# The dense features' share of the first dense layer, computed once for three batches ahead of the main loop

## The diff under test

In the main loop, `dense_first` keeps its four products with `sum01`; the four with the 16 dense features are left in it for the last batch alone. For the first three batches these are made once, ahead of the first tile, in the place of the four `warm_up` products: four products of 384 columns into four PSUM banks, from which ScalarE copies them with the bias to `from_dense` in SBUF. VectorE adds `from_dense` to the finished `top` bank in one operation of 128x512 per batch and writes `hid1`, and ScalarE's relu works on `hid1` in one operation in place of four. The places of the second and third dense layer move back (2,16 to 3,7 and 3,3 to 3,12, of places counted from the batch's last tile). To make room, `sum01` and `sum2` have one buffer each in place of two, `keep01` two slots in place of three, and `ids` and `dense` lie in the staging space; `dense_last` is one DMA more.

```diff
-WARM_PRODUCTS, KEEP_WARM_PRODUCTS = 4, 3
+KEEP_WARM_PRODUCTS = 3
-KEEP01_SLOTS, KEEP2_SLOTS = 3, 2
+KEEP01_SLOTS, KEEP2_SLOTS = 2, 2
-MLP_AT = ((2, 12), (2, 16), (3, 3))
-MLP_RELU_AT = ((2, 16), (3, 2), (3, 8))
+MLP_AT = ((2, 12), (3, 7), (3, 12))
+ADD_AT = (3, 2)
+MLP_RELU_AT = ((3, 4), (3, 11), (3, 16))
...
+        ids = stage_all[:, 71, :].bitcast(I32)
+        dense = stage_all[0:DENSE, 56:56 + BATCH // P, :].rearrange("p k n -> p (k n)")
+        dense_last = sb("dense_last", [DENSE, P])
+        from_dense = sb("from_dense", [P, HID1 // P, BATCH - P])
...
+        def from_dense_to(m):
+            return (h[2], top, y[1], y[2])[m][:, 0:BATCH - P]
...
             def dense_relu(bt, layer):
+                if layer == 0 and bt < BT - 1:
+                    act.wait_ge(s_added, bt + 1)
+                    act.activation(hid1[:, :, :], hid1[:, :, :], ACT.Relu).then_inc(s_hid[0], HID1 // P)
+                    return
...
+            for m in range(HID1 // P):
+                act.wait_ge(s_from_dense, m + 1)
+                act.activation(from_dense[:, m, :], from_dense_to(m), ACT.Identity,
+                               bias=bt1[:, m:m + 1]).then_inc(s_from_dense_copied, 1)
...
             def sum_kept01(t):
-                if t >= 2 * TPB:
-                    dve.wait_ge(s_top[0], t // TPB - 1)
+                if t >= TPB:
+                    dve.wait_ge(s_first, t // TPB)
...
             def sum_kept2(t):
-                if t >= 2 * TPB:
-                    dve.wait_ge(s_top[0], t // TPB - 1)
+                if t >= TPB:
+                    dve.wait_ge(s_top[0], t // TPB)
...
+            def add_from_dense(bt):
+                dve.wait_ge(s_top[0], bt + 1)
+                dve.wait_ge(s_from_dense_copied, HID1 // P)
+                if bt:
+                    dve.wait_ge(s_top[1], bt)
+                dve.tensor_tensor(hid1[:, :, :], top[:, :].rearrange("p (m n) -> p m n", n=P),
+                                  from_dense[:, :, bt * P:(bt + 1) * P], ALU.add).then_inc(s_added, 1)
...
             def dense_first(bt):
                 for m in range(HID1 // P):
-                    pe.matmul(top_of(bt, 0, m), wt1[:, 0, m * P:(m + 1) * P], sum01[:, bt % 2, :],
-                              start=m == 0 or (m == 1 and bt == BT - 1), stop=False)
-                for m in range(HID1 // P):
-                    pe.matmul(top_of(bt, 0, m), wt1_dense[:, m * P:(m + 1) * P], dense[:, bt * P:(bt + 1) * P],
-                              start=False, stop=False)
+                    step = pe.matmul(top_of(bt, 0, m), wt1[:, 0, m * P:(m + 1) * P], sum01[:, :],
+                                     start=m == 0 or (m == 1 and bt == BT - 1), stop=False)
+                step.then_inc(s_first, 1)
+                if bt == BT - 1:
+                    for m in range(HID1 // P):
+                        pe.matmul(top_of(bt, 0, m), wt1_dense[:, m * P:(m + 1) * P], dense_last[:, :],
+                                  start=False, stop=False)
...
-            pe.wait_ge(s_dense_weights, 16 * 7)
+            pe.wait_ge(s_dense_weights, 16 * 8)
             pe.wait_ge(s_xx, 64)
-            warm_up(WARM_PRODUCTS)
+            for m in range(HID1 // P):
+                pe.matmul(from_dense_to(m), wt1_dense[:, m * P:(m + 1) * P], dense[:, 0:BATCH - P],
+                          start=True, stop=True).then_inc(s_from_dense, 1)
```

More of the change, by code:

```diff
@@ L186, in cin_tower @@
         xx = nc.dram_tensor("xx", (TILES, ROWS, N), F32).ap()
-        ids = sb("ids", [P, P], I32)
         base = sb("base", [P, 1], I32)
@@ L213, in cin_tower @@
         bt2 = sb("bt2", [P, HID2 // P])
-        dense = sb("dense", [DENSE, BATCH])
-        sum01 = sb("sum01", [P, 2, P])
-        sum2 = sb("sum2", [P, 2, P])
+        dense_last = sb("dense_last", [DENSE, P])
+        from_dense = sb("from_dense", [P, HID1 // P, BATCH - P])
+        sum01 = sb("sum01", [P, P])
+        sum2 = sb("sum2", [P, P])
         hid1 = sb("hid1", [P, HID1 // P, P])
@@ L258, in cin_tower @@
         s_hid_dve = sem("s_hid_dve")
+        s_from_dense = sem("s_from_dense")
+        s_from_dense_copied = sem("s_from_dense_copied")
+        s_added = sem("s_added")
+        s_first = sem("s_first")
         s_row = sem("s_row")
@@ L337, in load_windows @@
                              rows_of(t, LC * k, (N, P), (1, LC * N))).then_inc(s_xb[t % 2][k], 16)
-            sp.dma_start(ids[:, :], t_["ids"]).then_inc(s_ids, 16)
+            sp.dma_start(ids, t_["ids"]).then_inc(s_ids, 16)
             sp.dma_start(base[:, :], t_["base"]).then_inc(s_ids, 16)
@@ L349, in _ @@
                              (wt3[:, :], t_["wt3"]), (bt1[:, :], t_["bt1"]), (bt2[:, :], t_["bt2"]),
-                             (dense[:, :], t_["dense"])):
+                             (dense_last[:, :], t_["dense_last"]), (dense, t_["dense"])):
                 sp.dma_start(dst, src).then_inc(s_dense_weights, 16)
@@ L392, in _ @@
             pool.wait_ge(s_ids, 32)
-            pool.tensor_tensor(idx[:, :], ids[:, :], base[:, :].broadcast_to([P, P]), ALU.add).then_inc(s_idx, 1)
+            pool.tensor_tensor(idx[:, :], ids, base[:, :].broadcast_to([P, P]), ALU.add).then_inc(s_idx, 1)
             pool.wait_ge(s_idx, 1)
@@ L457, in _ @@
             act.activation(w_rest[:, :], stage_rest[:, 0, :], ACT.Copy).then_inc(s_w_hi, 1)
-            act.wait_ge(s_dense_weights, 16 * 7)
+            act.wait_ge(s_dense_weights, 16 * 8)
             act.wait_ge(s_xg[0], 16 * GATHERS)
@@ L518, in sum_kept01 @@
                 dve.wait_ge(s_keep[1], t + 1)
-                if t >= 2 * TPB:
-                    dve.wait_ge(s_top[0], t // TPB - 1)
-                dve.tensor_reduce(sum01[:, t // TPB % 2, TB * (t % TPB):TB * (t % TPB + 1)],
+                if t >= TPB:
+                    dve.wait_ge(s_first, t // TPB)
+                dve.tensor_reduce(sum01[:, TB * (t % TPB):TB * (t % TPB + 1)],
                                   keep01[:, t % KEEP01_SLOTS, :].rearrange("p (b e) -> p b e", e=E), AX_X,
@@ L526, in sum_kept2 @@
                 dve.wait_ge(s_keep[2], t + 1)
-                if t >= 2 * TPB:
-                    dve.wait_ge(s_top[0], t // TPB - 1)
-                dve.tensor_reduce(sum2[:, t // TPB % 2, TB * (t % TPB):TB * (t % TPB + 1)],
+                if t >= TPB:
+                    dve.wait_ge(s_top[0], t // TPB)
+                dve.tensor_reduce(sum2[:, TB * (t % TPB):TB * (t % TPB + 1)],
                                   keep2[:, t % KEEP2_SLOTS, :].rearrange("p (b e) -> p b e", e=E), AX_X,
                                   ALU.add).then_inc(s_sum2, 1)
+            def add_from_dense(bt):
[5 more added lines that the diff above has]
+                                  from_dense[:, :, bt * P:(bt + 1) * P], ALU.add).then_inc(s_added, 1)
             def dense_relu(layer):
@@ L567, in _ @@
                     subtract_rest(t)
+                if (bt := batch_due(ADD_AT, r, place)) is not None and bt < BT - 1:
+                    add_from_dense(bt)
                 if (t := tile_due(SUM01_AT, r, place)) is not None:
@@ L639, in dense_products @@
                     for m in range(HID1 // P):
-                        step = pe.matmul(top_of(bt, 0, m), wt1[:, 1, m * P:(m + 1) * P], sum2[:, bt % 2, :], start=False,
+                        step = pe.matmul(top_of(bt, 0, m), wt1[:, 1, m * P:(m + 1) * P], sum2[:, :], start=False,
                                          stop=m == HID1 // P - 1 or (m == 2 and bt == BT - 1))
@@ L661, in dense_products, with warm_up @@
                 step.then_inc(s_top[layer], 1)
-            def warm_up(count):
-                for _ in range(count):
+            def warm_up():
+                for _ in range(KEEP_WARM_PRODUCTS):
                     pe.matmul(top[:, :], w_whole[:, 0, 0, :], w_whole[:, 0:2, :, :].rearrange("p g c n -> p (g c n)"),
@@ L681, in _ @@
                     if t == 0:
-                        warm_up(KEEP_WARM_PRODUCTS)
+                        warm_up()
                 if (bt := dense_first_due(r, place)) is not None:
@@ L750 @@
         "dense": give("dense", a["dense_ctx"].T),
+        "dense_last": give("dense_last", a["dense_ctx"].T[:, BATCH - P:]),
     }
```

## The computation

```
e = stack([tbl_f[ids[:, f]] for f in range(32)], axis=1)      # 512 x 32 x 16
x0 = h = e
for i in range(3):                                             # cross layers, 128 outputs each
    z = (x0[:, :, None, :] * h[:, None, :, :]).reshape(B, F * G, E)
    y = relu(einsum('oc,bce->boe', W[i], z) + b[i])
    x_keep, h = (y[:, :64], y[:, 64:]) if i < 2 else (y, y)
    xs.append(x_keep)
z = sum(concatenate(xs, axis=1), axis=2)                       # 512 x 256
h = concatenate([z, dense_ctx], axis=1)                        # dense_ctx: 512 x 16
h = relu(h @ W_top1 + b_top1)                                  # 272 x 512
h = relu(h @ W_top2 + b_top2)                                  # 512 x 256
y = h @ W_top3                                                 # 256 x 1
```

## Baseline

| | before |
|---|---|
| median of three executions | 514.44 us |
| the profiled execution's own time | 516.33 us |
| its span in the profile | 514.5 us |
| TensorE (PE) busy | 480.1 us, 93% |
| VectorE (DVE) busy | 450.5 us, 88% |
| GpSimd (POOL) busy | 403.3 us, 78% |
| ScalarE (ACT) busy | 260.9 us, 51% |
| mean granted TensorE clock | 0.993 of full speed |

### Profiler output for the unedited kernel

One profiled execution on the slowest core, in us unless ns is written; L12 is line 12 of the kernel. 1 busy time (PEld: TensorE's weight loads), 2 busy tenths in 40 slices (PEclk: granted clock), 3 DMA queues, 4 the chain that ended last, 5 costly groups with the idle time before them and its releaser, 6 DMA issues.

```text
span 514.5 us, 5149 instructions
## 1 busy us (share of the span) xinstructions
PE 480.1 (93%) x1678; PEld 303.4 (59%) x1678; DVE 450.5 (88%) x412; ACT 260.9 (51%) x316; POOL 403.3 (78%) x241
## 2 busy tenths in 40 slices
PE   0487799999999999999999999999999999999996
PEld 0133466566666667566666667566666667566664
DVE  0476799999999898899999998899999999996991
ACT  0141456465655546564545636554554647554541
POOL 5877299999999897898989798898989584654740
PEclk9998989999999999999999999999999999999999
DMA  7587967765758475756656565756656564250000
GB/s 268 187 282 252 397 219 299 230 251 177 285 148 316 128 235 181 271 194 221 246 168 216 181 231 194 240 212 203 225 154 243 214 236 164 95 232 0 0 2 0
DMA packets 35757, 102.86 MB, mean 200 GB/s; under 512 B 6001, under 2 KB 18545, under 8 KB 27410
## 3 DMA queue, kind: packets, MB, share of 16 engines
q1 hardware_dynamic: 31138, 100.78, 54.3%
q0 software_dynamic: 4096, 1.06, 2.6%
q10 hardware_dynamic: 496, 0.69, 0.4%
HBM read 97.26 MB, written 5.24 MB: 199 GB/s over the span
## 4 chain that ended last, share of the span: by engine, by line
PE 87%; POOL 5%; DMA 4%; issue 2%; SPq 1%; ACT 1%; DVE 0%; DVEq 0%
PE y L595 40%; PE y L588 14%; PE y L607 14%; PE y L589 14%; POOL xg L382 5%; DMA xb<-xx 2%; DMA xg<-in_table,idx 1%; PE top L646 1%; PE top L624 1%; PE top L640 1%; PE y L613 1%; PE top L621 1%; DMA xx<-xg 0%; DMA base<-in_base 0%; PE top L659 0%
## 5 line engine op out<-in xcount | busy, mean ns | idle before, releaser
L389 POOL TENSOR_TENSOR zl<-z,zh 128x1024 fp32r<-128x1024 f32 x108 | 258.4, 2401 | 67.9 <-ACT zh L412 66.7
L498 DVE TENSOR_TENSOR z<-xb,h 128x1024 f32<-128x1024 f32 x209 | 247.8, 1212 | 7.7 <-ACT h L435 5.5
L595 PE MATMUL y<-z,w_whole 128*128 128x512 f32 x512 | 241.8, 599 | 5.6 <-DVE z L498 4.8
L412 ACT ACTIVATE zh<-z 128x1024 fp32r<-128x1024 f32 x113 | 119.6, 1059 | 140.1 <-DVE z L498 132.7
L382 POOL DMA_INDIRECT xg<-in_table,idx x128 | 144.3, 1127 | 28.3 <-issue 27.0
L595 PEld LDWEIGHTS y<-z,w_whole 128*128 128x128 f32 x512 | 96.8, 191 | 86.7 <-issue 72.5
L588 PE MATMUL y<-zh,w_hi 128*128 128x512 f32 x320 | 131.8, 412 | 4.2 <-ACT zh L412 4.2
L607 PE MATMUL y<-zl,w_hi 128*128 128x512 f32 x320 | 133.9, 508 | 0.0
L589 PE MATMUL y<-zh,w_lo 128*128 128x512 f32 x320 | 125.4, 392 | 0.0
L607 PEld LDWEIGHTS y<-zl,w_hi 128*128 128x128 f32 x320 | 60.6, 189 | 49.8 <-issue 42.6
L588 PEld LDWEIGHTS y<-zh,w_hi 128*128 128x128 f32 x320 | 60.1, 188 | 24.0 <-issue 6.5
(11 more groups left out here) (48 smaller groups left out, 122.1 us busy)
## 6 DMA issues: line engine op xcount, KB each, us to landing
xb<-xx SPq DMA_DIRECT2D x64, 1024.0 KB, 6.6
xs<-xx SPq DMA_DIRECT2D x31, 512.0 KB, 5.4
xy<-xx SPq DMA_DIRECT2D x32, 256.0 KB, 5.2
xx<-xg SPq DMA_DIRECT2D x31, 128.0 KB
xg<-in_table,idx POOLq DMA_INDIRECT x128, 4.0
z<-in_w_split SPq DMA_DIRECT2D x1, 1280.0 KB, 7.1
wt<-in_wt SPq DMA_DIRECT2D x2, 512.0 KB, 8.8
xx<-xg SPq DMA_DIRECT2D x31, 32.0 KB
```

Of the source, the lines that this page charges most:

```text
L389: pool.tensor_tensor(zl_of(layer, t, g), z_of(layer, t, g), zh_of(layer, t, g).bitcast(F32), ALU.subtract).then_inc(s_zl_pool, 1)
L412: act.activation(zh_of(layer, t, g), z_of(layer, t, g), ACT.Copy).then_inc(s_zh, 1)
L498: dve.tensor_tensor(z_of(layer, t, g), many, one.unsqueeze(1).broadcast_to([P, GC, N]), ALU.mult).then_inc(s_z, 1)
L595: step = pe.matmul(acc, w_whole[:, n, j, :], zs[:, j, :], start=opens and j == 0, stop=ends and j == GC - 1)
```

## Expected

The prediction took TensorE to bound the kernel where the change acts: 514.4 us less 3.2 for three groups gave 511.2, plus 0.3 for VectorE's small waits, so 511.5 us, with a range of 509.7 to 513.9.

## Timing with the edit

The edit saved 0.59% of the run time.

The changed kernel takes 510.8 us (median of 11 executions, 509.6 to 513.11) against 514.44 us (11 executions, 512.47 to 516.41). The medians lie 3.6 us apart; the ratio on record with the result is 0.9941 with a 95% interval of 0.9923 to 0.9959, which is 3.0 us less (2.1 to 4.0). The profiled execution took 512.19 us, with a span of 510.4.

A forecast was written before the change was run, and what follows sets the result against it.

The forecast's parts named there:

- TensorE sets the pace of the loop: Between 60 and 450 us TensorE is busy 387.6 of 390 us at full clock, so work leaving its queue shortens the kernel.
- The price of a group, 1.08 us: In the loop, one group of four dense-feature products on TensorE costs 1.08 us; three removed groups save 3.2 us.
- the added 0.3 us for VectorE's waits: Allowance of 0.3 us put on the 511.2 us sum for small waits of VectorE.
- VectorE's additions are free: Three 128x512 additions of 0.68 us, 2.0 us in all, leave VectorE at about 377 of 387 us, under TensorE.
- The forecast's way to a slower kernel: VectorE loses its lead at each addition and TensorE starves some 2 us each: 517.2 us; chance of slower 0.08.
- The fewer buffers and the later places cost nothing: Fewer buffers for the sums leave more than nine places between writer and reader, taken as no wait.
- The start changes by nothing: Ahead of the loop, the first real product still waits for z, whose data come by DMA; change in time: nothing.
- were to end a microsecond sooner than the old: At the start, the new products with 384 columns in place of 512 should end about a microsecond sooner.
- a lower clock that falls into time ruled by the gathers: At the start, a lower clock would fall mostly into time in which the chain hangs on the gathers.

## Review

### Why the prediction was right, and where a step of it was off

**The main cause.** The change is faster because TensorE, which has no idle time between 100 and 450 us, has 12 products fewer to make there, for 1.28 us per batch of four. The way from tile 1 to tile 15 is measured between the moments at which ScalarE takes the layer-2 result of each. With these products alone left out of the kernel before, it took 385.43 us; the changed kernel took 385.41 and the kernel before 389.29. With the products alone put back into the changed kernel it took 389.31 us, at a ratio to the kernel before of 0.9993 (0.9975 to 1.0011). The forecast time was 511.5 us, in a range of 509.7 to 513.9, and the measured one 510.8.

**TensorE sets the pace of the loop.** This held: from 60 to 450 us it is busy 387.6 of 390 us before and 387.4 after. On the page of the kernel before it is at 90% or more from the sixth of the 40 slices on, about 64 us, and not from the fifth.

**The price of a group, 1.08 us, was too small.** The prediction read it as the distance from the group's first start, 169.90 us, to the next product's, 170.98. What a group of 16-row products costs in the loop is 1.28 us: the interval between tiles that holds it fell from 29.93 to 28.65. The other 0.2 us lie outside the stretch that was read. The group ahead of it took 0.98 us until the dense one started, and 0.81 us with the dense one gone; the first product behind it took 0.34 us until its successor, and 0.32 with the group gone. Some 0.4 us of the 1.28 is the price of going from products of 128 rows to products of 16 and back: with 128 rows in weights and columns of the same four products the interval was 29.55 us, and within either group the starts were 0.11 us apart, so the extra time lies at the changes. So the sum should have been 3 x 1.28 = 3.9 us in place of 3.2 and the added 0.3 us for VectorE's waits nothing; both errors made the gain too small. The measured difference of 3.0 us (2.1 to 4.0) holds 3.9, 3.2 and the forecast 2.9 alike, and only the trace tells them apart.

The Trainium skill ("TensorE: Matmul & The Clock Gate", Part 2, "Step-by-step: what each phase is for") says that the engine pulls weight loads ahead of running products when their row groups do not conflict or when the load goes to the background buffer. The trace agrees between loads of one form: at 168.69 us a load starts 0.23 us ahead of its product. At the two changes between 128 and 16 rows no load was pulled ahead of its product. The Trainium skill says in the same step that the number of rows does not matter for a load's time; a load took 187 ns with 16 rows and 191 ns with 128 here, which agrees with it.

**VectorE's additions are free.** This held. The three took 2.0 us at 681 ns each and waited for nothing. Made four times over, 6.3 us more, they lengthened the way from tile 1 to tile 15 by 1.3 us, all in the third batch. The forecast's way to a slower kernel was that VectorE loses its lead at each addition and TensorE starves. With the additions made four times TensorE did wait, 0.69 us, in one batch of the three; with single additions it had no idle time from 100 to 450 us.

**The fewer buffers and the later places cost nothing.** This held: with the products put back and all of this in place, the way from tile 1 to tile 15 was 0.02 us from that of the kernel before. The dense layers' work after `dense_first` takes 58.94 us with its two tiles, 58.95 before.

**The start changes by nothing: right in the sum, wrong in its terms.** The new products, with 384 columns in place of 512, were to end a microsecond sooner than the old. They ended a microsecond later, near 26.4 us in place of 25.4. They had begun 0.7 us later, at 20.99, and took 5.4 us. The forecast had set out from 4.09 us for the old ones, from 21.28 us on; that row holds seven of their eight instructions, and the eight took 5.1 us from 20.30. Behind them tile 0's first eight matmul instructions took 6.17 us in place of 3.96, and until about 32 us they ran at the lower of TensorE's two speeds (0.85 us from start to start, later 0.43), so that tile 0's result `h` came at 33.49 us in place of 30.51. In two other runs with the same new products, which began 1.4 and 1.6 us earlier, it came at 30.75 and 31.19 us. The prediction allowed for a lower clock that falls into time ruled by the gathers, and that part was right: in both kernels VectorE waits for the same load behind the gathers, until 60.62 and 60.54 us. How much time there was to spare was not forecast. With four 128x512 products put in front, `h` came at 35.08 us, and in that trace VectorE did not wait for the load any more: the late first tile had become the limit. Its time was still 510.17 us, and its tile 1 came within 0.4 us of the traces in which the load landed early, so the time to spare had only just run out.

### What to carry to other kernels

Where TensorE is full, each small product taken out of the loop is worth its price there, and that price is best read from the distance between two like points of the loop with and without the group, not from the first start of the group to the next: here the second gave 1.08 us and the first 1.28. Four products with 16 rows between products with 128 cost 1.28 us here and the same four with 128 rows 0.9, so it pays to gather such products in one place where time is free. A slower start is harmless as long as a DMA chain that the change does not touch ends later: look for the first instruction of both traces that waits for it, and compare from there. If no instruction waits for it any more, the time to spare is used up.

### What the runs showed of the hardware

- In these traces products with weights of 16 rows did not raise TensorE's clock and did not hold it. In the changed kernel TensorE was busy 5.44 of the 5.5 us from 21 us on with them, and the eight 128x512 instructions behind ran at the lower level of 1.2 GHz until about 32 us, 0.85 us from start to start, so that the eight took 6.17 us; in the two other runs that start the same way they took 5.44 and 6.03 us. In a run whose warm-up of 6.7 us with 128-row weights had raised the clock, so that four 16-row instructions took 1.45 us in place of 2.76, the granted clock fell to 0.51 right behind them, from 29.7 to 33.0 us, and the eight instructions took 5.40 us. In the kernel with the products alone left out, where 128-row products stand ahead of them too, they took 3.70 us at 1.00. The Trainium skill ("TensorE: Matmul & The Clock Gate", Part 1, "What's actually happening") says that the default state is throttled and activity releases it. The traces agree: in the kernel before the first 128x512 instructions start 0.85 us apart, and from about 23 us on 0.43. Behind 5.4 us of 16-row products the lower level was still there.
- The profile's granted clock can read 1.00 where the products run at the lower speed: for 27 to 30 us of the changed kernel it gives 1.00, with the starts 0.85 us apart. The durations decide.
- Going from products of 128 rows to products of 16 and back cost 0.4 us per group of four products (29.93 us for the interval against 29.55).
- The traces differ by up to 3 us in the start alone (tile 1's layer-2 result is taken between 114.07 and 117.16 us), with no relation to what was changed, while the 389.3 us behind it agreed within 0.02 us in the two traces that had the same products. Behind the last tile two of the seven traces took 9.5 and 9.7 us in place of 8.1; there the granted clock read 0.51 from 505.5 to 509.0 us and 0.62 from 503.0 to 507.5 us.
